# Projecting the first value tile right behind a convolution, in a gated cross-attention and routing kernel on eight cores

**Profile.** How to read it: one execution, slowest core, us unless ns; L and a number is a source line. 1 busy time by engine, 2 the same in 40 slices (tenths; PEclk the granted TensorE clock), 3 DMA queues, 4 the chain that set the end, 5 groups by cost and what they waited for, 6 DMA issues and landing times.

```text
span 600.8 us, 8786 instructions; the slowest of 8 cores (594.6 to 600.8 us)
## 1 busy us (share of the span) xinstructions
PE 546.5 (91%) x3329; PEld 385.6 (64%) x3329; DVE 520.3 (87%) x755; ACT 271.7 (45%) x320; POOL 295.1 (49%) x227
## 2 busy tenths in 40 slices
PE   1787899999999999996989999999999799888897
PEld 1554688888888887885657744344467556565675
DVE  2698699999999999998788478999798988899983
ACT  2666313222322223220664411115556568899890
POOL 0382887878788768740146610017677720400400
PEclk9999999999999999998899989999999859999999
DMA  5876245548463544440300500001000200000000
GB/s 131 249 194 149 45 115 87 131 98 145 100 125 87 96 99 90 110 89 9 87 2 2 194 0 1 19 0 71 0 1 0 71 1 2 2 2 1 2 20 19
DMA packets 24771, 39.70 MB, mean 66 GB/s; under 512 B 3637, under 2 KB 8501, under 8 KB 24730
## 3 DMA queue, kind: packets, MB, share of 16 engines
q1 hardware_dynamic: 24154, 39.07, 28.1%
q10 hardware_dynamic: 576, 0.07, 0.1%
HBM read 37.14 MB, written 0.69 MB: 63 GB/s over the span
## 4 chain that ended last, share of the span: by engine, by line
PE 28%; DVE 16%; issue 4%; ACT 3%; POOL 1%; DVEq 0%; ACTq 0%
PE psum L1049 8%; DVE sb_work L1925 3%; PE psum L1739 3%; PE psum L1728 3%; PE psum L1774 2%; PE psum L1107 2%; DVE sb_choice L1281 1%; PE psum L1100 1%; PE psum L1757 1%; PE psum L1076 1%; DVE sb_x L1223 1%; DVE sb_work L1376 1%; PE psum L1131 1%; DVE psum L1362 1%; ACT sb_region_b L2229 1%
## 5 line engine op out<-in xcount | busy, mean ns | idle before, releaser
L626 POOL TENSOR_TENSOR sb_region_c<-sb_region_a,sb_region_b 128x2048 f32<-128x2048 f32 x30 | 112.4, 3749 | 40.0 <-DVE sb_kv_low L698 38.7
L681 PE MATMUL psum<-sb_kv_high,sb_windows_high 128*128 128x512 f32 x320 | 125.8, 393 | 2.3 <-DVE sb_kv_low L698 2.3
L681 PE MATMUL psum<-sb_kv_low,sb_windows_high 128*128 128x512 f32 x320 | 125.2, 391 | 0.0
L681 PE MATMUL psum<-sb_kv_high,sb_windows_low 128*128 128x512 f32 x320 | 125.1, 391 | 0.0
L600 ACT CAST sb_kv_high<-sb_region_c 128x2048 fp32r<-128x2048 f32 x30 | 57.3, 1909 | 149.4 <-PE psum L681 141.2
L1049 PE MATMUL psum<-sb_region_d,sb_region_b 128*128 128x512 f32 x192 | 94.5, 618 | 0.9 <-DVE sb_work L1376 0.9
L1925 DVE TENSOR_SCALAR_CACHE_REDUCE sb_work<-psum,sb_small 128x1024 f32<-128x1024 f32 x64 | 79.4, 1278 | 4.1 <-PE psum L1728 2.5
L723 DVE TENSOR_TENSOR sb_region_c<-psum,sb_turned_ctx 128x2048 f32<-128x2048 f32 x31 | 71.1, 2292 | 4.0 <-PE psum L681 0.9
L698 DVE TENSOR_TENSOR sb_kv_low<-sb_region_c,sb_kv_high 128x1792 fp32r<-128x1792 f32 x30 | 70.7, 2356 | 3.1 <-ACT sb_kv_high L600 3.1
L681 PEld LDWEIGHTS psum<-sb_kv_high,sb_windows_high 128*128 128x128 f32 x320 | 60.5, 189 | 16.4 <-issue 3.7
L728 DVE TENSOR_REDUCE sb_region_a<-sb_region_c 128x256 f32<-128x2048 f32 x31 | 70.5, 2276 | 0.0
(11 more groups left out here) (289 smaller groups left out, 935.9 us busy)
## 6 DMA issues: line engine op xcount, KB each, us to landing
sb_windows_high<-k_parts SPq DMA_DIRECT2D x32, 256.0 KB, 3.9
sb_windows_low<-k_parts SPq DMA_DIRECT2D x32, 256.0 KB, 4.5
sb_x<-x SPq DMA_DIRECT2D x4, 1024.0 KB, 7.4
sb_region_c<-ctx SPq DMA_DIRECT2D x16, 256.0 KB, 5.0
sb_turned_ctx<-ctx_turned SPq DMA_DIRECT2D x32, 128.0 KB, 2.2
sb_region_d<-L_xattn_Wkv SPq DMA_DIRECT2D x4, 512.0 KB, 4.1
sb_keys<-L_ffn_weight SPq DMA_DIRECT2D x1, 1024.0 KB, 7.4
sb_x<-L_ffn_expert_w SPq DMA_DIRECT2D x1, 1024.0 KB
```

Source lines behind the costliest of these rows:

```text
L626: nc.gpsimd.tensor_tensor(four(m.kv[g]), v[:, :, g, :].unsqueeze(2).to_broadcast(shape), c[:, :, g, :].unsqueeze(3).to_broadcast(shape), A ...
L681: last = nc.tensor.matmul(m.psum[:, NC * u + lc, :], weights, rows[:, u, chunk], start=(mc == 0 and n == 0), stop=(mc == lc and n == len(p ...
```

**Starting point.**

- time, median of 3 runs: 602.83 us (600.18 to 620.89)
- the profiled execution: its time, its span: 602.86 us, 600.8 us
- cores of that execution: 594.6 to 600.8 us, granted clock 0.974 to 0.98
- PE busy: 546.5 us (91%)
- DVE busy: 520.3 us (87%)
- ACT, POOL busy: 271.7, 295.1 us
- chain that ended last: PE, DVE: 28%, 16%
- of it L1049 (projection of values and keys): 8% of the span
- L1049 PE MATMUL: x192 records, 94.5 us, 618 ns each

**Computes.**

```python
# L0_xattn: long convolution of gated products (H = 32 groups of 8 heads, L = 512)
kv = vr[:, :, :, None, :] * x2r[:, :, None, :, :]
y = jnp.fft.irfft(jnp.fft.rfft(kv, n=fft_size) * k_f, n=fft_size)[..., :L] + kv * skip
out = jnp.einsum('bhijl,bhil->bhjl', y, x1r)
# L0_ffn: each of 16 experts takes its top 128 tokens of all 2048
S = jax.nn.softmax(xf @ router_w + router_b, axis=-1)
G, idx = jax.lax.top_k(S.T, k)
out = jnp.einsum('ekh,hd->ekd', xf[idx], expert_w) + expert_b
y = jnp.zeros((bs, h)).at[idx.reshape(-1)].add((G[..., None] * out).reshape(-1, h))
# L1_xattn: 16 heads, every query sees the keys of the whole context (2048)
kv = (cond @ Wkv + bkv).reshape(1, -1, 2, H, hd)      # cond = ctx, 2048 x 512
q, k = _fq_sym(q * scale, axis=-1), _fq_sym(k, axis=-1)
v = _fq_sym(v, axis=2)                                # scale over all 2048 tokens
attn = _fq_unsigned(jax.nn.softmax(jnp.einsum('bhqd,bhkd->bhqk', q, k)), axis=-1)
out = jnp.einsum('bhqk,bhkd->bhqd', attn, v) @ Wp + bp
# L1_ffn: product with a ternary weight, plus bias
```

**Patch.** The four matmuls of value tile 0 move ahead of the beats, behind the last product of the convolution. Each later half tile up to tile 7 is projected two beats earlier, so tiles 1 to 7 fill beats 0 to 13, and beats 14 and 15 hold no projection. VectorE takes tiles 0 to 7 at the odd beats 1 to 15, where it took them at the even beats 2 to 16. From beat 16 on everything is as before. The semaphore `values_done` is now made in a place that both stages see.

```diff
+    m.values_done = ctx.enter_context(nc.semaphore("values_done"))
...
                 if g < NG - 1:
                     last.then_inc(conv_done, 1)
 
+
+            pe.wait_ge(m.w_kv_loaded, 16 * NC)
+            pe.wait_ge(gated, NG - 1)
+            for c in range(NC):
+                last = nc.tensor.matmul(m.psum[:, 2, :], by_tile(m.cT)[:, c, NT // 2, :], m.w_kv[:, c, D:2 * D],
+                                        start=(c == 0), stop=(c == NC - 1))
+            last.then_inc(m.values_done, 1)
+
...
-    values_done = sem("values_done")
+    values_done = m.values_done
...
                 step()
-            if b < BEATS:
+            if b < ROUTE.stop - PER:
+                project((b + PER) // 2, b % 2)
+            elif ROUTE.stop <= b < BEATS:
                 project(b // 2, b % 2)
             if b in ROUTE:
...
                 step()
-            if b % 2 == 0 and 2 <= b <= VALUE_BEATS:
+            if b % 2 and b < ROUTE.stop:
+                take_values(b // 2)
+            if b % 2 == 0 and ROUTE.stop < b <= VALUE_BEATS:
                 take_values(b // 2 - 1)
```

**Estimate beforehand.** Bounds in turn: the drained pipeline behind the convolution, VectorE's additions in mixing beats, TensorE in routing beats. Terms -1.9 + 2.3 - 2.4 = -2.0 us against 602.8 give 600.8; with the lowest earlier run 600.18, forecast 600.6, range 597.5 to 604.0 us.

**Outcome.** The edit cost 1.3% of the run time.

| | before | changed |
|---|---|---|
| time, median | 601.6 us | 608.88 us (608.51 to 609.81) |
| ratio to the kernel before | 1 | 1.0133 (95%: 1.0113 to 1.0153) |
| span of the slowest core | 600.8 us | 606.4 us |
| PE busy there | 546.5 us | 554.7 us |
| DVE, ACT, POOL busy there | 520.3, 271.7, 295.1 us | 520.3, 271.4, 294.9 us |

Only TensorE's busy time grew, by 8.2 us, with the same 3329 matmul records: the same work at a lower clock.

What follows compares the result with a forecast made beforehand.

Steps and rivals of the forecast that it cites:

- The gap: Behind the convolution: tile 0's matmuls fit a 4.71 us idle gap, the clock stays up, first beats give back about 1.9 us.
- The mixing beats: In the mixing beats each engine has 2.6 us of work per beat in either order: no change.
- The step that failed first: At beat 8 the half tile waits for VectorE's take of value tile 3 behind the statistics: plus 2.3 us.
- The step that failed second: Beats 14 and 15 lose 3.4 us of TensorE work; 2.9 us gained after copy waits, less 0.5 us for earlier half clock.
- The other side: Clock falls behind the convolution and throughout beats 14 and 15, so neither gain arrives, beat 8's wait stays: 604.5 us.

**Why the prediction was wrong.**

It forecast 600.6 us, a sum of 2 us less, and a range of 597.5 to 604.0 us. The kernel took 608.9 us, and the measured ratio of 1.0133 is 8 us more on 601.6 us. The main cause of the loss is a wait of 2.3 us that the change makes on TensorE at beat 8, and the half clock that comes with this wait and costs 4.1 us more in the mean of the cores: moving VectorE's take of value tile 3 from behind the statistics to one beat earlier, and nothing else, brought the ratio from 1.0133 to 1.0017.

Point by point, in the mean of the eight cores, each figure between the staging of the first mixed tile and the moment named:

| step of the prediction | forecast | measured |
|---|---|---|
| tile 0 fits the idle gap behind the convolution and keeps the clock up | -1.9 us | -2.1 us |
| no change in the mixing beats | 0 | +0.5 us |
| TensorE waits at beat 8 for the take of tile 3 | +2.3 us | +2.3 us |
| half clock with that wait | not in the sum | +4.1 us |
| beats 14 and 15 without projection, with a longer half clock behind | -2.4 us | +0.8 us |
| sum (of unrounded terms) | -2.0 us | +5.5 us |

- **The gap.** Right in mechanism and nearly in size. The clock stayed at 1.00 and the first transposes took 1.08 us in place of 1.94. With four unused matmuls in the gap and every beat as before, the kernel was 0.3% faster (0.9969, 0.9951 to 0.9986), so the gain is the clock's, not that of a tile less to project. The Trainium skill, "TensorE: Matmul & The Clock Gate", section "HAM oscillation — how this bites in real kernels", describes a TensorE that waits for a transfer between bursts of matmuls, falls back to half the clock and starts each next burst cold; this case's rows agree, though TensorE waited for ScalarE's copy here: 0.51 at 282 us after two us of idleness before the change, and 1.00 there after it.
- **The mixing beats.** The forecast gave each engine 2.6 us of work per beat in either order. But the change puts two of VectorE's instructions, the take of a value tile and the running maximum, into the same odd beats, and in beat 5 both stand behind the statistics and ahead of the addition of beat 6. That addition started 18.29 us after the staging, against 17.77 us with only the gap behind the convolution filled, and beat 8 came 0.5 us later. TensorE also waited 0.42 us at beat 6, but off this path.
- **The step that failed first: beat 8.** The half tile of beat 8 has to wait for VectorE's take of tile 3 behind the statistics. This wait was foreseen and sized right (the half tile started 2.4 us later, beat 14 2.3 us). The failure is its price: it was put into the sum as idleness alone, with no half clock. On the slowest core TensorE was idle 1.01 us between the transposes of beat 8, then 2.28 us, and was busy 1.81 of 4 us from 304 to 308 us; the clock fell to 0.50 at about 307.6 us. The half tile took 3.78 us, the logits 3.43 us (1.96 us at full clock), and the clock came back only at about 321 us. The moment of the fall differs by core, from 0.5 us into the wait (two cores, the slowest among them) to 1.4 us behind its end, so the wait's length alone doesn't say when the clock goes. With the wait as long but filled by two unused matmuls, the clock stayed at 1.00 at this place on all eight cores and beat 14 started 4.1 us earlier; with the wait gone it started 6.3 us earlier. Both parts are so shown, the wait with 2.3 us and the half clock with 4.1 us in the mean.
- **The step that failed second: the last two routing beats.** The forecast was 2.9 us gained by the work taken out, less 0.5 us for a half clock that comes sooner. Without projection, beat 14 took 3.12 us in place of 4.33, and where the clock held through both beats (three cores) they took 2.4 us less than before. But with only transposes and matmuls of 16 columns left, the clock fell in beat 15 on five cores and right behind its logits on the other three, and was at half for 9 us in place of 2, most of it in the softmax. On the slowest core the last logits took 3.50 us and the next half tile 3.41 us. So the longer half clock cost about 3.2 us (2.4 us gained by the work, 0.8 us lost in the end) and not 0.5. With VectorE's take of tile 3 one beat earlier, so that its wait was gone, putting 3.4 us of unused matmuls back into beats 14 and 15 brought the token weights 1.3 us earlier; the times point the same way without being clear (ratio 0.9993 against 1.0017, intervals overlap).
- **From 5.5 us to 8.** The time is that of the slowest core. The half clock at the border lasted 3.4 us on two cores and 13.7 us on two others, so the latest core lost 7.4 us where the mean lost 5.5. The slowest cores of the two profiled executions differ by 5.6 us in their spans (600.8 and 606.4 us), as that of the changed kernel began the mixing 1.8 us earlier (282.13 against 283.90 us); 8 us is what the measured ratio gives. What makes up its last half us stays open.
- **The other side as it was named** had the clock fall behind the convolution and in beats 14 and 15. The second came true in part (the fall came in beat 15 or right behind it, not in beat 14), the first did not, and the place that mattered most, beat 8, was in neither.

**What to carry to other kernels.**

Before a wait is priced by its length, look at the granted clock and at TensorE's busy time around it: where TensorE was already half idle or doing small matmuls, 2.3 us of wait cost 6.3 us here. In the thin stretches of this kernel, work was worth more in its place than out of it, even when its result was not used; taking it out, as in beats 14 and 15 or 8 and 9, gave back nothing. And when a consumer is moved one beat earlier, look at what stands ahead of it in that beat of its own engine (here the statistics of the last mixing beat), and at what it then delays (here the addition of beat 6).

**What the runs showed of the hardware that I had not expected.**

- The clock fell once without any long single wait. In the last routing beats of the changed kernel, on its slowest core, TensorE had no idleness over 0.24 us from 340.6 us on, and was busy 3.76 of 4 us in the window from 344 us in which the clock went to 0.64. What it did until then was transposes and matmuls of 16 columns. With beats 8 and 9 empty the clock stayed at 0.50 from 312 to 316 us, in which TensorE was busy all the time with such work; there, though, a wait of 1.74 us stood ahead of the fall.
- At the border the fall isn't tied to the end of the wait. On two cores it came when only 0.5 us of the 2.28 us had passed, on three shortly before the end, and on three 0.9 to 1.4 us behind it.
- The half clock at the border lasted between 3.4 and 13.7 us on the cores of one execution of the changed kernel, though all eight waited the same 2.27 to 2.28 us. The same program so gives each core another time, and the slowest decides.
- Once the clock stays up, the cores agree: beat 14 started at 50.43 to 50.45 us on all eight with the take of tile 3 early, and at 54.14 to 58.50 us in the changed kernel.
